# The second row's first blocks turned ahead of the first row's other half, with fewer warm-up products

**Profile.** How to read it: one execution, slowest core, us unless ns; L and a number is a source line. 1 busy time by engine, 2 the same in 40 slices (tenths; PEclk the granted TensorE clock), 3 DMA queues, 4 the chain that set the end, 5 groups by cost and what they waited for, 6 DMA issues and landing times.

```text
span 167.8 us, 2242 instructions; the slowest of 8 cores (167.0 to 167.8 us)
## 1 busy us (share of the span) xinstructions
PE 162.4 (97%) x806; PEld 136.1 (81%) x806; DVE 123.5 (74%) x171; ACT 97.7 (58%) x117; POOL 26.8 (16%) x21
## 2 busy tenths in 40 slices
PE   6998999999999999999999999999999999999983
PEld 5887888888888888888888888888888888888982
DVE  4534789958389847857668999785687798999721
ACT  3242877719564564555576978664334597778430
POOL 2500386000404020030223407000000000000000
DMA  5999999999999999999754799999998669992000
GB/s 112 256 284 260 300 329 324 325 328 323 337 350 287 238 348 250 267 307 188 267 150 133 226 293 308 272 353 323 320 345 299 192 186 307 292 304 98 2 0 0
DMA packets 13009, 42.30 MB, mean 252 GB/s; under 512 B 2607, under 2 KB 2735, under 8 KB 12998
## 3 DMA queue, kind: packets, MB, share of 16 engines
q1 hardware_dynamic: 10694, 37.96, 71.4%
q0 software_dynamic: 2304, 4.20, 10.3%
HBM read 46.34 MB, written 0.00 MB: 276 GB/s over the span
## 4 chain that ended last, share of the span: by engine, by line
PE 97%; DVE 1%; ACT 0%; issue 0%; DVEq 0%
PE acc_ps L490 23%; PE acc_ps L492 23%; PE acc_ps L491 23%; PE fill_ps L379 6%; PE fill_ps L368 6%; PE fill_ps L407 4%; PE acc_ps L407 4%; PE fill_ps L408 2%; PE acc_ps L408 2%; PE acc_ps L374 1%; PE acc_ps L484 1%; PE acc_ps L403 0%; DVE X L804 0%; PE acc_ps L404 0%; PE acc_ps L423 0%
## 5 line engine op out<-in xcount | busy, mean ns | idle before, releaser
L688 DVE TENSOR_TENSOR wsp<-wraw,wsp 128x1024 fp32r<-128x1024 f32 x69 | 83.1, 1223 | 22.8 <-ACT wsp L508 18.9
L508 ACT ACTIVATE wsp<-wraw 128x1024 fp32r<-128x1024 f32 x69 | 72.3, 1058 | 34.0 <-PE acc_ps L492 23.8
L490 PE MATMUL acc_ps<-wsp,X 128*128 128x512 f32 (+1 forms) x178 | 69.4, 390 | 0.0
L492 PE MATMUL acc_ps<-wsp,X 128*128 128x512 f32 (+1 forms) x178 | 67.7, 380 | 0.0
L491 PE MATMUL acc_ps<-wsp,X 128*128 128x512 f32 (+1 forms) x178 | 67.5, 379 | 0.0
L492 PEld LDWEIGHTS acc_ps<-wsp,X 128*128 128x128 f32 x178 | 33.5, 188 | 6.4
L491 PEld LDWEIGHTS acc_ps<-wsp,X 128*128 128x128 f32 x178 | 33.6, 189 | 5.8
L490 PEld LDWEIGHTS acc_ps<-wsp,X 128*128 128x128 f32 x178 | 33.5, 188 | 5.8
L319 POOL DMA_INDIRECT rem<-tables,lists x8 | 15.6, 1948 | 60.8 <-DMA rem<-tables,lists 46.4
L523 ACT ACTIVATE X<-fill_ps 128x512 fp32r<-128x512 f32 (+1 forms) x22 | 12.4, 568 | 18.1 <-PE fill_ps L368 18.1
L705 DVE TENSOR_TENSOR X<-fill_ps,X 128x512 fp32r<-128x512 f32 (+1 forms) x19 | 12.5, 661 | 7.2 <-ACT X L523 6.8
(11 more groups left out here) (82 smaller groups left out, 77.5 us busy)
## 6 DMA issues: line engine op xcount, KB each, us to landing
wraw<-units SPq DMA_DIRECT2D x69, 512.0 KB, 7.6
late<-late_bias SPq DMA_DIRECT2D x1, 640.0 KB, 9.0
and_bias<-and_bias_row SPq DMA_DIRECT2D x1, 512.0 KB, 9.4
pair<-dense SPq DMA_DIRECT2D x1, 324.0 KB
staged<-bias_rows SPq DMA_DIRECT2D x1, 141.1 KB
rows<-tables,lists POOLq DMA_INDIRECT x8, 11.3
rem<-tables,lists POOLq DMA_INDIRECT x8, 8.4
ident<-ident_in SPq DMA_DIRECT2D x1, 68.0 KB, 5.1
```

The costliest lines, as they stand in the source:

```text
L490: pe.matmul(ps, xhi, whi, start=not begun[r], stop=False)
L492: mm = pe.matmul(ps, xhi, wlo, start=False, stop=end)
L508: act.activation(wsp[:, u % SPLIT, 0, :], wraw[:, u % RAW, :], ACT.Copy).then_inc(w_hi, 1)
L688: dve.tensor_tensor(wsp[:, u % SPLIT, 1, :], wraw[:, u % RAW, :], wsp[:, u % SPLIT, 0, :].bitcast(f32), ALU.subtract).then_inc(w_split, 1)
```

**Old kernel.**

| what | value |
|---|---|
| time, median of 3 | 170.25 us (170.23 to 170.93) |
| the profiled execution's own time | 169.6 us |
| its span, slowest core (4) | 167.8 us |
| spans of the eight cores | 167.0 to 167.8 us |
| TensorE busy | 162.4 us (97%) |
| VectorE busy | 123.5 us (74%) |
| ScalarE busy | 97.7 us (58%) |
| DMA moved | 42.30 MB, 252 GB/s on average |
| share of TensorE in the chain that ended last | 97% |

**Reference program.**

```python
e = stack([tbl_f[ids[:, f]] for f in range(8)], axis=1)      # 1024 x 8 x 1024, fp32
x_not = take(e, [2, 3], axis=1)
t = tanh(relu(x_not @ Wn1 + bn1) @ Wn2 + bn2)
iv = e.at[:, [2, 3], :].set(t)
def pair_fuse(pairs, W1, b1, W2, b2):
    v = concatenate([take(iv, pairs[:, 0], axis=1), take(iv, pairs[:, 1], axis=1)], axis=-1)
    return relu(v @ W1 + b1) @ W2 + b2
z = (and_out.sum(1) + or_out.sum(1) + remaining fields) / count
h = relu(concatenate([z, dense_ctx], 1) @ W_top1 + b_top1)
y = relu(h @ W_top2 + b_top2) @ W_top3
```

**Patch.** The fill of row 1's first two blocks (slot 1, k0 = 0) moves from the third to the second place, ahead of row 0's blocks 4 to 7. The warm-ups ahead of row 0 go from 31 to 28, those ahead of row 1 from 4 to 1. As a fill's number sets its bank and its count, the opening products now wait for two fills where they waited for three.

```diff
-WARM_UPS, MORE_WARM_UPS = 31, 4
+WARM_UPS, MORE_WARM_UPS = 28, 1
 ...
 FILLS = (
-    [Fill(-1, -1, "row", 0, 0), Fill(-1, -1, "row", 0, FB), Fill(-1, -1, "row", 1, 0, blocks=2)]
+    [Fill(-1, -1, "row", 0, 0), Fill(-1, -1, "row", 1, 0, blocks=2), Fill(-1, -1, "row", 0, FB)]
     + [Fill(0, 0, "row", 1, 2, blocks=2), Fill(0, 2, "row", 1, FB)]
```

**Predicted.** TensorE, busy 97% of the span, bounds the kernel; it is ready 1.9 us earlier but waits for row 1's gather, leaving gains of 1.1 us (core 4) and 0.5 us (core 1): 170.25 - 0.7 = 169.55 us, within 168.95 to 170.4.

**Outcome.** Run time stayed within half a per cent, down by 0.34%.

The changed kernel took 169.65 us in the median of 20 executions (169.17 to 171.31); the kernel before took 170.29 us beside it (20 executions, 169.96 to 172.29). The ratio is 0.9966 with a 95% interval of 0.995 to 0.9983, so the change is faster by 0.34%, about 0.6 us.

The account below looks back on a forecast made before the run.

Parts of the forecast that it names:

- That the kernel is bound by TensorE, and that an earlier first product reaches the end: Whole kernel: TensorE busy 97% of the span; an earlier first product (13.68 us) reaches the end unless something later holds it.
- That TensorE would be ready for the second row 1.9 us earlier, at 10.9 us: Before row 1: six warm-ups (1.5 us) and four row-0 blocks (0.4 us) taken out make TensorE ready about 1.9 us earlier.
- That the second row's gather is the floor, landing near 11.45 us on one core and 12.55 on another: Row 1's gather: TensorE waits for its landing, so core 4 gains about 1.1 us, core 1 about 0.5 us.
- That 0.94 us pass from the second row's first block to the first product: From the turning of row 1 to the first product (12.74 to 13.68): 0.94 us, left as it is.
- The four blocks of the first row's other half: After row 1's first blocks: the four row-0 blocks now following fit into the 0.56 us wait for ScalarE's copy.
- its 1.9 us: Ahead of row 1: sum of six warm-ups, 1.5 us, and four row-0 blocks, 0.4 us.
- The prediction's 0.7 us: Whole kernel: gain of the slowest core, nearer to core 1's 0.5 us than core 4's 1.1 us; 170.25 to 169.55 us.
- The way to a slower end: longer idle time brings TensorE back to its slow pace: Around row 0: idle past 1 us slows TensorE, costing 1.6 us again, ending near 171.2 us; chance of slower 0.10.

**Why the prediction held in size and sign, and where a step of it missed.**

The forecast was 169.55 us, 0.7 us less than before; measured were 169.65 us, ratio 0.9966. **The main cause is that TensorE reaches the second row's first blocks sooner, with four blocks and three warm-ups fewer between the two rows, and that the landing of that row's gather stops the gain there.** On the core shown before, these blocks were turned at 12.74 us and after the change at 12.10; over all cores the first real product moved from 13.64 to 13.18 us. With the wait for that gather alone taken away (and so without the second row's first 256 features), the first product came at 12.55 us and the kernel took 168.95 us, ratio 0.9924: the gather withholds about as much again as the change gives.

- *That the kernel is bound by TensorE, and that an earlier first product reaches the end.* Right on average. From the first bias product, the start of stage n2 at 35 to 39 us, to the end take 130.7 to 130.8 us on 59 of the 64 cores of the eight traced kernels. The kernel without the wait opened 0.63 us earlier than the change and its cores ended 0.68 us earlier. The prediction only thought that later work could follow an earlier start. On the other five cores it took 131.2 to 131.7 us, each with a wait of 0.2 to 0.5 us near 53 us for rows that VectorE puts in place; none of them belongs to the kernel before or to the change, two to the kernel without the wait.
- *That TensorE would be ready for the second row 1.9 us earlier, at 10.9 us.* This step failed. It counted the three warm-ups ahead of the first row as time won, and gave the first row's own gather no term: the first row's blocks were assumed to start 0.75 us sooner. They started at 10.98 us against 10.94, after a wait of 0.93 us for that gather. In the kernel before that gather landed at 10.53 us on average over the cores and its blocks were turned from 10.87 us, so there were some 0.3 us to win and not 0.75, and two cores waited for it already; after the change it landed at 10.78 us. With this cut alone the kernel took 170.79 us beside 170.66 for the one before (ratio 1.0011, 0.9983 to 1.0038): no gain that can be told from the noise. TensorE was ready for the second row at about 11.85 us on that core, 0.9 us earlier than before, not 1.9. The forecast survived it because the second gather lands later still; of the 0.8 us that the prediction expected as a wait for it on this core, 0.25 us were left, and 0.93 us were spent ahead of the first row.
- *That the second row's gather is the floor, landing near 11.45 us on one core and 12.55 on another.* Right as a mechanism; the sizes were read from a single execution and moved. On the first core the blocks were turned at 12.10 us instead of 11.6, so it gained 0.58 us at the first product instead of 1.1; on the other at 12.49 us, a gain of 0.54 as forecast (0.5). That agreement holds some luck: the prediction took the first core's time of issue, 5.85 us, for the other core too, which issued its gather at 5.70 us before the change and at 6.34 us after it. By the median of its two gathers a core had 5.6 to 6.7 us from issue to landing before the change and 5.8 to 6.7 us after, and the value isn't the core's own: the first core went from 5.6 to 6.2, the other from 6.7 to 5.9.
- *That 0.94 us pass from the second row's first block to the first product.* Nearly: 1.00 us. The four blocks of the first row's other half do fit into the wait for ScalarE, which was 0.56 us before the change and doesn't appear after it.
- *Which part does it.* The prediction added the parts up to its 1.9 us. They overlap: the new order alone gave 0.47 us of the mean core span, both cuts of warm-ups alone 0.50, the cut between the rows alone 0.37, the order with that cut 0.61, and with all three the mean core span is the same 167.29 us as with the order and that one cut. The four blocks moved and the three warm-ups between the rows each shorten the same 1.8 us between the rows; once the gather is waited for, more shortening gives nothing. The prediction's 0.7 us came out right in size, 0.64 us by the medians, though it was a guess between two cores of one execution.
- *The way to a slower end: longer idle time brings TensorE back to its slow pace.* It didn't decide the result, but it is real. With the cut ahead of the first row alone, one core of eight idled 2.06 us, fell to a granted clock of 0.50, the 1.2 GHz level, took 3.40 us instead of 1.80 from the first row's blocks to the second's (the 1.6 us that the prediction priced) and ended 1.4 us behind the next slowest core. In the 20 timed executions of the change, two (170.78 and 171.31 us) had core 4 at a mean clock of 0.990 with a span of 169.0 and 169.5 us, the mean clock that the traced core showed; that these two had the same cause is inferred, as no trace of them exists. It isn't special to the change: of 42 executions of the kernel before that list their cores, two (171.93 and 171.97 us) had a core at 0.990 and 0.988 with a span of 170.1 and 170.2 us; with the cut ahead of the first row alone it was three of twelve. The Trainium skill, in "TensorE: Matmul & The Clock Gate", Part 1 (The HAM clock gate), says that the throttled state is the default and activity releases it; the traced core agrees with it, at 0.50 after the idle time and back at 1.00 from 15.9 us on, while at the start of the kernel the column reads 1.00 from the first product.

**What to carry to other kernels.**

When work is cut ahead of a wait, the gain ends at the next thing that lands, so give every transfer on the way a term (here both gathers, not only the last) and take it from several cores and executions: on the two cores compared the landing time after the issue moved by 0.6 and 0.8 us. To learn what a wait still withholds, run the same instructions on data that is already there; that priced the floor here in one run. Warm-up products should end about when the data lands: too many delay the work behind them (three between the rows were worth 0.37 us), too few open an idle gap, and after one of 2.06 us the clock had fallen.

**What the runs showed of the hardware.**

**The warm-ups' length isn't fixed.** The same 31 products took 8.78 to 9.50 us on the cores of the kernel before, 9.25 to 10.20 with the order alone, 8.69 to 10.17 with the cut between the rows. Before the change, on core 4, the profile shows 9 of them in the first 4 us and 13 in the next 3, all at a granted clock of 1.00, so the clock column doesn't show this slow start:

```profile
1.60:5.60 4.00, 4.00 (x9) 1.00 0.88 193
5.60:8.60 3.00, 3.00 (x13) 1.00 1.03 285
```

**Stage n1 runs at one of two paces.** From the first real product to the first bias product TensorE executes the same instructions in either 22.98 or 23.35 us (each within 0.01) on 61 of the 64 traced cores, without a wait that the profile shows; the other three took 23.39 to 23.61 us. On the cores of the kernel before the granted clock is 1.00 at either pace. A pair of its products repeats every 0.347 or 0.353 us on average. Four cores of eight had the shorter time before, one of eight after. That adds 0.13 us to the mean (23.30 against 23.17) and is why the profiled spans gained 0.3 us where the first product gained 0.46. Over the eight profiles it was 18 cores of 64. It was seen less often on cores that waited for row 1 (3 of 23) than on those that didn't (15 of 41); with so few cores that may be chance, and what decides it stays open.
